# First-layer eviction on VectorE, with GELU applied in place to half a hidden block

### What does this kernel compute?

```python
xn = _layernorm(x)
q, k, v = jnp.split((xn @ w_in.T + b_in).reshape(b, l, h, -1), 3, axis=-1)
att = softmax(jnp.einsum('blhd,bmhd->blmh', q, k) * scale, axis=2)
opt = jnp.einsum('blmh,blhd->blhd', att, v).reshape(b, l, d)
attn = opt @ w_out.T + b_out
shared = new_gelu(xn @ Wfc_s + bfc_s) @ Wproj_s + bproj_s
for e in range(8):
    h = new_gelu(xn @ Wfc[e] + bfc[e]) @ Wproj[e] + bproj[e]
    routed = routed + h * gate[:, e:e + 1]
out = x + attn + shared + routed
```

### What was edited?

The GELU eviction on ScalarE becomes a bias addition on VectorE, from PSUM into `hbuf`. After the 16th and the 32nd hidden tile ScalarE applies GELU in place to half of `hbuf` (128x8192). The instruction is emitted ahead of that group's attention unit. The second layer's first matmuls wait for the first half alone, those from `k == 16` on for the second.

```diff
+            ms_gelu_half = [None, None]
             for g2 in range(NHC // 2):
...
-                    msgl = pl.emit("scalar", lambda s, b=b, hm=hm, e=e: s.activation(
-                        hbuf[:, hm * 512:(hm + 1) * 512], bank(b),
-                        AF.Gelu_apprx_tanh,
-                        bias=bfc_sb[:, e * 32 + hm: e * 32 + hm + 1]),
-                        [("pT", last)], inc="pS")
-                    bk.release([b], "pS", msgl)
+                    msev = pl.emit("vector", lambda v, b=b, hm=hm, e=e:
+                                   v.tensor_scalar_add(
+                                       hbuf[:, hm * 512:(hm + 1) * 512], bank(b),
+                                       bfc_sb[:, e * 32 + hm: e * 32 + hm + 1]),
+                                   [("pT", last)], inc="pV")
+                    bk.release([b], "pV", msev)
+                if g2 == NHC // 4 - 1 or g2 == NHC // 2 - 1:
+                    half = 0 if g2 == NHC // 4 - 1 else 1
+                    ms_gelu_half[half] = pl.emit(
+                        "scalar", lambda s, half=half: s.activation(
+                            hbuf[:, half * 8192: (half + 1) * 8192],
+                            hbuf[:, half * 8192: (half + 1) * 8192],
+                            AF.Gelu_apprx_tanh),
+                        [("pV", msev)], inc="pS")
                 if g2 % 2 == 1:
                     mring.done(cc)
                     if qk_queue:
                         emit_qk_unit(*qk_queue.pop(0))
-            ms_gelu_all = pl.cnt["pS"]
...
-                            w = [wready, ("pS", ms_gelu_all)] + bk.acquire(b)
+                            w = [wready, ("pS", ms_gelu_half[0])] + bk.acquire(b)
...
                             w = [wready]
+                            if k == NHC // 2 and i == 0:
+                                w.append(("pS", ms_gelu_half[1]))
```

### What does the profiler show before the change?

How to read it: one execution, slowest core, us unless ns; L and a number is a source line. 1 busy time by engine, 2 the same in 40 slices (tenths; PEclk the granted TensorE clock), 3 DMA queues, 4 the chain that set the end, 5 groups by cost and what they waited for, 6 DMA issues and landing times.

```text
span 6496.4 us, 60065 instructions; the slowest of 8 cores (6447.0 to 6496.4 us)
## 1 busy us (share of the span) xinstructions
PE 5175.2 (80%) x21139; PEld 2129.3 (33%) x21139; DVE 1776.6 (27%) x2911; ACT 2306.8 (36%) x2727; POOL 311.7 (5%) x598
## 2 busy tenths in 40 slices
PE   5178887888888878887888888878888888888878
PEld 1033333333333333333333333333333333333333
DVE  4632223222222222222222222222222222200024
ACT  0044444444343424443443344434443444411100
POOL 0000000000000000000000000000000000000000
PEclk8588999999998999899998899999998999999976
DMA  2045555555555555554555455545555555566621
GB/s 60 0 76 104 106 104 99 104 104 104 94 108 100 107 91 105 103 107 91 105 109 103 92 106 110 104 91 106 108 103 98 107 108 107 106 123 118 124 52 52
DMA packets 91270, 633.61 MB, mean 98 GB/s; under 512 B 10944, under 2 KB 11584, under 8 KB 16736
## 3 DMA queue, kind: packets, MB, share of 16 engines
q0 software_dynamic: 84816, 612.42, 50.9%
q1 hardware_dynamic: 6160, 17.34, 0.7%
HBM read 1233.52 MB, written 8.39 MB: 191 GB/s over the span
## 4 chain that ended last, share of the span: by engine, by line
PE 48%; ACT 16%; DMA 14%; DVE 11%; issue 10%; DVEq 1%; ACTq 0%; POOLq 0%; SPq 0%
PE psarena L677 24%; PE psarena L632 15%; DMA wring<-wproj_s 9%; ACT ebuf L573 6%; ACT hbuf L639 5%; ACT L573 4%; DVE mxT L566 3%; DMA wring<-wfc_s 2%; PE psarena L515 2%; DVE acc L701 2%; DVE t_v L698 2%; PE psarena L554 1%; DMA wring<-wprojs_s 1%; ACT ebuf L583 1%; PE psarena L666 1%
## 5 line engine op out<-in xcount | busy, mean ns | idle before, releaser
L677 PE MATMUL psarena<-hbuf,wring 128*128 128x512 bf16 x9216 | 2219.4, 402 | 580.3 <-ACT ebuf L583 244.4
L632 PE MATMUL psarena<-xn,wring 128*128 128x512 bf16 x9216 | 2161.2, 395 | 312.3 <-ACT hbuf L639 266.5
L677 PEld LDWEIGHTS psarena<-hbuf,wring 128*128 128x128 bf16 x9216 | 929.6, 102 | 1899.8 <-issue 968.1
L632 PEld LDWEIGHTS psarena<-xn,wring 128*128 128x128 bf16 x9216 | 911.9, 101 | 1566.3 <-issue 617.8
L639 ACT ACT_TABLE_LOAD x257 | 329.7, 1283 | 2706.3 <-PE psarena L632 2688.2
L639 ACT ACTIVATE hbuf<-psarena,bfc_sb 128x512 bf16<-128x512 f32 x1152 | 792.0, 688 | 522.4 <-PE psarena L632 452.3
L698 DVE TENSOR_TENSOR t_v<-g_sb,psarena 128x512 f32<-128x512 f32 x256 | 175.9, 687 | 2333.9 <-PE psarena L677 2313.6
L566 DVE TENSOR_REDUCE mxT<-psarena 128x1 f32<-128x2048 f32 x256 | 586.7, 2292 | 356.2 <-PE psarena L554 348.4
L573 ACT ACTIVATE ebuf<-psarena,negT 128x2048 f32<-128x2048 f32 x256 | 503.7, 1968 | 3.1
L573 ACT ACT_TABLE_LOAD x256 | 328.4, 1283 | 162.9 <-DVE negT L568 150.6
L577 DVE RECIPROCAL recT<-sT 128x1 f32<-128x1 f32 x256 | 42.0, 164 | 1121.7 <-ACT ebuf L573 1121.7
(11 more groups left out here) (88 smaller groups left out, 1197.4 us busy)
## 6 DMA issues: line engine op xcount, KB each, us to landing
wring<-wfc_s POOLq DMA_DIRECT2D x256, 1024.0 KB, 8.2
wring<-wproj_s POOLq DMA_DIRECT2D x256, 1024.0 KB, 8.3
wring<-wfcs_s POOLq DMA_DIRECT2D x32, 1024.0 KB, 8.6
wring<-wprojs_s POOLq DMA_DIRECT2D x32, 1024.0 KB, 8.2
xstage<-x_in SPq DMA_DIRECT2D x16, 512.0 KB, 3.3
out<-ostage SPq DMA_DIRECT2D x16, 512.0 KB, 2.6
ipring<-win_s POOLq DMA_DIRECT2D x8, 512.0 KB, 9.5
wring<-win_s POOLq DMA_DIRECT2D x2, 1024.0 KB, 7.5
```

Of the source, the lines that this page charges most:

```text
L632: tn.matmul(bank(b), mring.tile(cc, ti), xn[:, k * L + t * 512: k * L + t * 512 + 512], start=(k == 0), stop=(k == NC - 1)),
L677: tn.matmul(bank(b), mring.tile(cck, ti), hbuf[:, k * 512:(k + 1) * 512], start=(k == 0 and not seeded), stop=(k == NHC - 1)),
```

### How fast was the old version?

| | before |
|---|---|
| median of 3 runs | 6508.61 us (6493.1 to 6614.34) |
| the profiled execution's own time | 6497.9 us |
| its span, slowest core | 6496.4 us |
| TensorE matmul, busy | 5175.2 us (80%) |
| VectorE, busy | 1776.6 us (27%) |
| ScalarE, busy | 2306.8 us (36%) |
| granted TensorE clock, mean over the span on that core | 0.897 |
| TensorE idle before first-layer matmuls (L632) | 312.3 us, of which 266.5 for ScalarE's GELU (L639) |
| TensorE idle before second-layer matmuls (L677) | 580.3 us, of which 244.4 for ScalarE's exponential (L573) |

### What was predicted before the run?

VectorE's in-order evictions and attention chain, plus two long GELUs ahead of exponentials, were to pace 32 rounds: 15.0 us, five steps of 10.1, one of 17.1, then 15.3, giving 98 against 85.1; 410 us more, 6910 us, range 6770 to 7020.

### What happened to the run time?

The edit cost 8.3% of the run time.

The change made the kernel slower: a median of 7151.82 us against 6577.17 in the same series, and a ratio of 1.083 with a 95% interval of 1.0738 to 1.0921. The medians hold executions in which the cores of one die ran at a lower granted clock; the ratio leaves those out, and without them the kernel took 7002 to 7037 us. Every execution after the change took longer than the slowest before it (6830.31 us). The rows after the change are those of core 6, the shortest span of the profiled execution (7023.1 us). Its granted TensorE clock was 0.79 over the first eight rounds and 0.88 over the other 24 rounds with attention, against 0.91 and 0.92 before.

A forecast was written before the change was run, and what follows sets the result against it.

The forecast's parts named there:

- long GELUs delay the exponential, and through it the evictions and the second layer: ScalarE, fourth and eighth groups: each 7.1 us GELU precedes an exponential; next evictions about 7 us late, second layer waits 15.3.
- the delayed step: From the fourth group's evictions to the next: 17.1 us, against 10.1 for each of five ordinary steps.
- the end of the round: Eighth group: from the start of the last evictions, the second layer's banks wait 15.3 us, long GELU included.
- VectorE's evictions bring no faster group: Groups of the 32 rounds with attention: 10.1 us on VectorE, no better than ScalarE's 9.6.
- The sum of 12.9 us a round, 410 in all: First matmul to second layer in rounds with attention: 98 us against 85.1, times 32 rounds.
- the ordinary group: A group without a long GELU: VectorE's evictions 3.3 us, then attention chain about 6.8, together 10.1.
- The start of the second group's evictions: Beginning of a round with attention: these evictions start at 15.0 us.
- only these stages move much: Only the 32 of 36 rounds interleaving attention-score units with first-layer groups should move much, 12.9 us each.
- The four rounds without attention: The rounds outside the 32 with attention: each gains at most a microsecond or two.
- the likeliest case: Whole kernel: 6910 us; slower by over 2% was given a chance of 0.92.
- the swaps around a long GELU hide behind the maximum: Fourth group: 7.1 us and two swaps of 1.28, less the hidden maximum of 2.29, leave about 7 us.
- The strongest other way: Evictions slip into VectorE's waits, groups run at TensorE's 8.1 us: near 6220 us; faster by over 2%: chance 0.03.

### Why was the prediction right in direction and short in size?

The main cause of the slowdown is the place and the length of the two GELUs over 8192 columns. Each takes 7.03 us and is queued on ScalarE ahead of an exponential that the attention chain on VectorE waits for; VectorE evicts in order, so TensorE waits too. In a round, eviction starts are 17.37 us apart instead of 10.35 where the first one stands, and the second layer starts 15.36 us after the last evictions instead of 8.34. That is 2 x 7.02 = 14.0 us, times 32 rounds 449 us, of the 527 by which the span grew (7023.1 us on the traced core 6, 6496.4 before). With the GELUs left out and everything else of the change kept, the kernel took 1.0058 times as long as before (1.0008 to 1.0108); with them it takes 1.083 times (1.0738 to 1.0921).

- **That long GELUs delay the exponential, and through it the evictions and the second layer: right.** The prediction put the delayed step at 17.1 us and the end of the round at 15.3; they measured 17.4 and 15.4. Part of the first match is rounding: its terms for the delay, 7.1 and two swaps of 1.28 less a maximum of 2.29, come to 7.4, and it wrote about 7. Measured are 7.02 us, since the negation of the maximum and the hand-overs hide some time too. Its estimate of 7.1 us for the GELU, drawn from 688 ns at 512 columns and 1968 at 2048, met 7.03. The Trainium skill (ScalarE: Activation LUTs, "What ACT_TABLE_LOAD costs") gives 0.833 ns for each element of a row; the traces agree, with 7030 ns for 8192 columns and 629 for the 512 of a shortened GELU, (7030 - 629) / 7680 = 0.833. With the same GELUs queued one place later, behind the attention unit, the kernel took 1.0275 times the time before, instead of 1.083: the order costs more than the work.
- **That VectorE's evictions bring no faster group: right.** The prediction had 10.1 us a group against ScalarE's 9.6; it is 10.35. With the evictions on VectorE and no GELU, a round takes 86.0 us against 85.1. The slower pace hardly shows, since the second group's evictions start about 2.2 us sooner than ScalarE's GELUs did, and since the second layer no longer waits for the scaled copy behind the last exponential, an estimated 1.7 us a round. The prediction did not name this second gain, though its sum contains it: it lets the second layer wait for the exponential alone.
- **The sum of 12.9 us a round, 410 in all: too small; this is the step that failed.** The mean round of the traced core went from 85.1 us to 100.7, 15.6 us more and 498 in all. The term that was mis-sized most is the ordinary group, taken as 3.3 us of evictions and about 6.8 of attention chain, 10.1 together. It measured 10.35 us in a single round of the trace, since the four evictions with their gaps take 3.43 and the chain 6.92, and 10.39 in the mean: over five such steps in each of 32 rounds, 46 us. The start of the second group's evictions, taken as 15.0 us into the round without rows to show it, was 15.1 in that round but 15.95 in the mean: 30 us. It was 17.3 in the first eight rounds, where the granted clock was 0.79, and 15.5 in the others, at 0.88. The delayed step and the end add about 12.
- **That only these stages move much: nearly right.** Of the 527 us, 29 lie outside them, where the sum had nothing: 20 in the second layers of the same rounds, all of it in the first eight, and most of the rest ahead of the first round. The four rounds without attention, which were to gain a microsecond or two each, gained nothing (556.5 us before, 557.3 after). The range ended at 7020 us, 110 above the likeliest case; core 6, the shortest of the traced execution, took 7023.1, and the measured median is 7151.82.
- **That the swaps around a long GELU hide behind the maximum: right there, not everywhere.** Both swaps, 2.6 us, fit into the 2.7 us from the start of VectorE's maximum to the start of the exponential in an ordinary group, so 7.02 us of delay are left of 7.03 of GELU and two swaps. With the GELU cut to 512 columns one swap of 1.28 us shows, and the kernel takes 1.0188 times the time before.
- **The strongest other way, that evictions slip into VectorE's waits: did not happen.** VectorE's wait for the exponential is 2.38 us in an ordinary group and 9.40 beside a GELU, and no eviction is done inside it.

The lower granted clock after the change (0.846 on core 6, 0.897 before) is not the main cause. Ordinary steps are 10.4 us at 0.86 after the change and at 0.96 with the GELUs left out, and the step with the long GELU averages 17.5 us in the first eight rounds, at 0.79, and 17.4 in the others, at 0.88. TensorE is busy for 69.8 us in a first-layer stage of 99.6 us, and was for 69.2 in one of 86.2. The first eight rounds, second layers included, grew by 19.7 us each and the others by 15.0, so 37 of the 527 us go with the lower clock. The prediction had no term for it. Between cores of the same traced execution it weighs more: the slowest, with a granted clock of 0.813 over its span, took 7155.7 us, against 7023.1 at 0.846.

The Trainium skill (ScalarE: Activation LUTs, "Rules for kernel authors") advises to group activations by table set. By that rule alone the change should gain, and on ScalarE's own account the trace agrees: table loads fell from 513 to 129, and its busy time from 2306.8 to 1527.9 us. The kernel did not follow, since ScalarE's latency to the next exponential is what the other engines wait for.

### What carries over to other kernels?

When small operations on an in-order engine are merged into one long one, ask which short, urgent instruction is queued behind it, and who waits for that: its whole length, less what another engine still has to do at that time, goes onto the chain. Busy time that falls on the engine that seemed to set the pace (here from 68.9 to 44.3 us a round) is no gain if the latency through it grows. If such an operation has to be long, emit it behind the urgent one, at a place where the consumer of its result is still far off.

### What was not expected of the hardware?

A table swap was not brought forward here. With a GELU of 512 columns in place of the long one, ScalarE was done at 2482.01 us and stood idle for 0.73 us; the load of the exponential's table began only when VectorE's maximum had arrived, and its 1.28 us were added to the chain. A swap that could have run in idle time was paid in full.

From the end of the long GELU to the start of the exponential, with the swap in between, the trace shows 1.37 us (5007.45 to 5008.82). The Trainium skill (ScalarE: Activation LUTs, "What ACT_TABLE_LOAD costs") gives 1283 ns for the load, as the trace does, and about 2.66 us in total for a switch, of which no row here shows the second half; the measurement decides for this kernel.
